# Block statistics summed over partitions by one masked-column product, or by four masked weights

**Profile.** One profiled execution on the slowest core, in us unless ns is written; L12 is line 12 of the kernel. 1 busy time (PEld: TensorE's weight loads), 2 busy tenths in 40 slices (PEclk: granted clock), 3 DMA queues, 4 the chain that ended last, 5 costly groups with the idle time before them and its releaser, 6 DMA issues.

```text
span 734.7 us, 9501 instructions
## 1 busy us (share of the span) xinstructions
PE 705.3 (96%) x3466; PEld 575.1 (78%) x3467; DVE 387.1 (53%) x796; ACT 326.9 (44%) x530; POOL 314.6 (43%) x292
## 2 busy tenths in 40 slices
PE   3999999999999999999999999999999999999995
PEld 2777788778986878787878887788788878878884
DVE  7889657867585237523653564156435535642410
ACT  5877465656643244334432533243444334443310
POOL 5336212102675275427442843573257338541002
PEclk9999999999999999999999999999999999999998
DMA  7436777792352732173246416440834274152013
GB/s 254 73 66 113 142 159 159 165 373 103 79 191 43 257 92 88 35 252 105 76 121 184 143 26 197 118 133 21 257 64 136 71 216 140 41 158 29 4 16 44
DMA packets 56979, 90.83 MB, mean 124 GB/s; under 512 B 8880, under 2 KB 42032, under 8 KB 50784
## 3 DMA queue, kind: packets, MB, share of 16 engines
q1 hardware_dynamic: 45728, 71.64, 31.6%
q0 software_dynamic: 10480, 18.06, 12.8%
q10 hardware_dynamic: 720, 0.46, 0.2%
HBM read 64.11 MB, written 17.63 MB: 111 GB/s over the span
## 4 chain that ended last, share of the span: by engine, by line
PE 83%; DVE 10%; ACT 3%; issue 3%; DMA 1%; POOL 0%; POOLq 0%; DVEq 0%; ACTq 0%
PE bank L1096 20%; PE bank L1097 20%; PE bank L1098 20%; PE bank L950 4%; PE bank L951 3%; PE bank L952 3%; PE bank L1025 3%; DVE w_lo L356 2%; PE bank L972 2%; PE bank L1171 1%; DVE bn L1281 1%; ACT w_hi L351 1%; PE bank L965 1%; DVE xs_parts L1323 1%; DVE mv L1290 1%
## 5 line engine op out<-in xcount | busy, mean ns | idle before, releaser
L1096 PE MATMUL bank<-xT_hi,w_hi 128*128 128x512 f32 (+1 forms) x498 | 188.1, 378 | 0.5 <-DVE h L1575 0.5
L1097 PE MATMUL bank<-xT_lo,w_hi 128*128 128x512 f32 (+1 forms) x498 | 187.7, 377 | 0.0
L1098 PE MATMUL bank<-xT_hi,w_lo 128*128 128x512 f32 (+1 forms) x498 | 187.7, 377 | 0.0
L545 POOL DMA_INDIRECT xg<-xn_rows,block_i x112 | 122.7, 1096 | 96.8 <-DVE bank L1560 62.7
L539 POOL DMA_INDIRECT out_x<-y,dst_i x40 | 74.6, 1866 | 176.3 <-DMA out_x<-y,dst_i 119.4
L1575 DVE TENSOR_TENSOR h<-bank,h 128x512 f32<-128x512 f32 (+1 forms) x64 | 42.2, 660 | 149.2 <-PE bank L1098 148.5
L356 DVE TENSOR_TENSOR w_lo<-w_raw,w_hi 128x2048 fp32r<-128x2048 f32 x46 | 105.2, 2287 | 17.5 <-ACT w_hi L351 17.5
L1096 PEld LDWEIGHTS bank<-xT_hi,w_hi 128*128 128x128 f32 x498 | 93.5, 188 | 18.1 <-DVE h L1575 1.0
L1098 PEld LDWEIGHTS bank<-xT_hi,w_lo 128*128 128x128 f32 x498 | 93.5, 188 | 17.0
L1097 PEld LDWEIGHTS bank<-xT_lo,w_hi 128*128 128x128 f32 x498 | 93.5, 188 | 17.0
L1096 PE MATMUL bank<-w_hi,hT_hi 128*128 128x512 f32 x242 | 94.2, 389 | 0.0
(11 more groups left out here) (209 smaller groups left out, 940.0 us busy)
## 6 DMA issues: line engine op xcount, KB each, us to landing
w_raw<-in_units SPq DMA_DIRECT2D x46, 1024.0 KB, 5.4
joint<-xs_parts SPq DMA_DIRECT2D x64, 128.0 KB, 3.7
out_x<-XT SPq DMA_DIRECT2D x17, 256.0 KB, 3.6
XT<-in_x SPq DMA_DIRECT2D x16, 256.0 KB, 7.1
xn_rows<-xnb SPq DMA_DIRECT2D x16, 256.0 KB, 2.5
raw_front<-in_units SPq DMA_DIRECT2D x2, 1024.0 KB, 9.0
xg<-xn_rows,block_i POOLq DMA_INDIRECT x112, 2.5
gate_row<-gate_rows,gate_i POOLq DMA_INDIRECT x40
```

The source lines that it names most:

```text
L545: pool.indirect_dma_start(out=blocks, out_offset=None, in_=xn_blocks, in_offset=bass.IndirectOffsetOnAxis(ap=index, axis=0)).then_inc(land ...
L1096: pe.matmul(bank, stationary[0], moving[0], start=start, stop=False)
L1097: pe.matmul(bank, stationary[0], moving[1], start=False, stop=False)
L1098: return pe.matmul(bank, stationary[1], moving[0], start=False, stop=stop)
```

**Starting point.**

| | before |
|---|---|
| median of 3 runs | 738.06 us (737.5 to 742.91) |
| profiled execution | 736.52 us, span 734.7 us |
| PE busy | 705.3 us (96%) |
| DVE busy | 387.1 us (53%) |
| ACT busy | 326.9 us (44%) |
| 14 to 30 us: PE, DVE busy | 16.00, 13.16 of 16.00 us |
| 30 to 60 us: PE, DVE busy | 28.69, 27.22 of 30.00 us |
| statistics products of x (L914) | 32 records, from 5.7 to 63.2 us |

**Computes.**

```python
x = x + conv(_ln_c(x), w3, w7, w15, w_mix)   # causal depthwise convs of 3, 7, 15 taps, then a mix of 96 -> 32
t = _to_tokens(x)                            # 2048 tokens of 512
t = t + ffn(_ln_t(t), gate_w, w1, w2, w3)    # 8 experts, top 2, silu-gated, hidden 1024
x = _from_tokens(t, x)
```

**Change tried.** The product of each x block becomes four products, one for each q, with weights `hops[:, q, :]`: `sumq` with all rows cleared but those of partitions with that q. Their moving operand is the 24 columns that `bn_stats` wrote; they land in the same columns of the bank as before. VectorE makes the four `hops` once, ahead of the first block, after a wait for `sumq`; for an x block it no longer does the masked multiplication, nor waits for its own `bn_stats`. `x_join` and everything for the output blocks stay as they are.

```diff
+        hops = at("hops", F_AT + 8 * KB, [P, NQ, P])
...
             def x_moments(r):
 
                 pe.wait_ge(x_spread, r + 1)
-                pe.matmul(B[6 + r % 2][:, 0:NB * NQ * 6], sumq[:], spread[r % 2][:].rearrange("p b q s -> p (b q s)"),
-                          start=True, stop=True).then_inc(x_hop, 1)
+                landing = B[6 + r % 2][:, 0:NB * NQ * 6].rearrange("p (b q s) -> p q b s", b=NB, q=NQ)
+                for q in range(NQ):
+                    ins = pe.matmul(landing[:, q, :, :], hops[:, q, :], bn6[r % 2][:], start=True, stop=True)
+                ins.then_inc(x_hop, 1)
...
                     dve.wait_ge(x_hop, r - 1)
-                spread_moments(XT[r], r % 2).then_inc(x_spread, 1)
+                for b in range(NB):
+                    ins = dve.bn_stats(bn6[r % 2][:, b, :], XT[r][:, b, :])
+                ins.then_inc(x_spread, 1)
...
+            dve.wait_ge(consts, 3)
+            for q in range(NQ):
+                dve.tensor_scalar(hops[:, q, :], sumq[:], maskq[:, q:q + 1], None, ALU.mult)
             x_stats(0)
```

**Forecast.** The prediction took TensorE and VectorE as nearly balanced in the first 65 us, with TensorE bounding every round after the change. Passes 9 us, less slack 3, plus start 1, gave 7 us of loss: 745 us, range 741 to 748.5.

**Effect.** Run time went up by 1.1%.

The changed kernel took 745.15 us (median of 4 runs, 744.97 to 748.54), against 737.87 us of the kernel before (median of 4, 737.5 to 742.91): ratio 1.0106, with an interval of 1.0079 to 1.0133. The profiled execution took 744.98 us, its span is 742.9 us (before 734.7).

What follows compares the result with a forecast made beforehand.

Steps and rivals of the forecast that it cites:

- six more passes cost 0.64 us a block in TensorE's stream: Statistics products of each x block: eight narrow passes take 0.85 us, 0.64 more than the pair now.
- TensorE's slack takes 3 us off the cost: Convolution rounds: TensorE's wait for VectorE, about 0.6 us a round, goes from the cost over five rounds, about 3 us.
- VectorE's saving buys at most that slack: Convolution rounds: dropping masked multiplications shortens VectorE's side by about 0.6 us, but gains at most TensorE's wait.
- TensorE would then bound every round: Rounds of three convolution steps: with the added passes TensorE, no longer waiting for VectorE, sets the time.
- the start loses 1 us, from block 0 and block 2: Start: block 0's passes delay its join, block 2's the first convolution; less the multiplications saved, 1 us of loss.
- the four masks cost nothing: Ahead of the first block: VectorE makes the four masks while it waits for x, at no cost.
- the 9 us: Convolution stream: fourteen of the sixteen blocks stand inside it, at 0.64 us more each, 9.0 us.
- The sum, 9 - 3 + 1 = 7 us: Whole kernel: passes 9 us, less slack 3, plus start 1, a loss of 7 us that nothing later gives back.
- within 1%: Whole kernel: measured time within 1% of the kernel before, chance 0.52.
- slower by over 1%: Whole kernel: measured time over 1% slower than the kernel before, chance 0.45.
- The way to the other side: Convolutions: narrow passes hide under the products' loads and drains, cost nothing, and the slack goes: 3 us less, 735 us.

Runs made afterwards that it cites:

- VectorE's part alone: Changed kernel without the masked multiplication, but with one product of two passes over 96 columns for each x block, as before: 735.42 us, ratio 0.9962.

**Why the prediction held, and where its terms were off.**

The main cause of the 7.3 us that the kernel lost, shown: the six additional passes (records of TensorE, two for each fp32 product) that TensorE makes for each x block. Each block's passes hold TensorE's stream for 0.88 us where they held it for 0.21. With four products for each block while VectorE kept its masked multiplication, a round of three convolution steps lasted 12.54 us, the same as in the changed kernel; with VectorE's multiplication left out and one product of two passes it lasted 10.80 us; before it was 11.40 us. VectorE's saving, 0.60 us a round where TensorE was not loaded, was worth nothing in the rounds beside the passes.

- *That six more passes cost 0.64 us a block in TensorE's stream.* Right, and slightly low: by the starts they cost 0.67. The rounds agree: (12.54 - 10.80) / 3 = 0.58 us a block, and 0.07 more for the 0.21 us a round that TensorE still waited in the kernel with VectorE's part alone. The basis was sound: a product's cost was taken from the spacing of starts, and that of a narrow one from the logits' sixteen passes with 8 columns, 0.106 us each. Passes of 24 columns came at 0.88 / 8 = 0.11 us, passes of 96 columns at 0.21 / 2 = 0.105. Fewer columns did not make a pass cheaper. The Trainium skill, in "TensorE: Matmul & The Clock Gate", section "LDWEIGHTS (loading the stationary operand)", makes a load of weights cost its columns over 1.2 GHz, which for 128 columns is an estimate of 0.107 us by that page; the spacing of the traces agrees with it. That the load is what sets the spacing was not tested by any run here.

- *That TensorE's slack takes 3 us off the cost.* Slack is the time that TensorE had waited for VectorE in the rounds. Right: of the passes' 8.4 us between the products of block 3 and the pause of TensorE late in the convolutions, the kernel before had waited away 3.1 us. But this is not VectorE's saving. The passes fill the slack whether VectorE multiplies or not, as the equal rounds show.

- *That VectorE's saving buys at most that slack.* Right as a bound. Alone it bought most of it and not all: 2.4 of the 3.1 us in that stretch, and 1.8 us in the whole time (735.42 against 737.24 us), as TensorE still waited about 0.2 us a round for a low part. In the changed kernel it bought none of it.

- *That TensorE would then bound every round.* Right: VectorE's wait for the statistics products rose from 4.8 to 18.0 us, and the wait of TensorE's loads of weights for low parts fell from 2.7 to 0.3 us.

- *That the start loses 1 us, from block 0 and block 2.* The size was right, 15.01 - 14.04 = 0.97 us at the first convolution product, but only one of the two causes counted. At the slow pace of the start the eight passes of block 2 hold the stream from 13.31 to 15.01 us, 1.70 us, where two held it for 0.42; they began 0.31 us earlier, since the multiplication was gone: 1.28 - 0.31 = 0.97. The passes of block 0 did delay its join, from 6.59 to 7.18 us, but that cost nothing in the end: when VectorE comes to the statistics of block 2, at 12.32 us before and 12.30 after, nothing of it is left. In between, VectorE's two subtractions for block 0 took 0.76 us, as in every kernel with eight passes there, and 1.72 us in every kernel with two; why, no run shows. With the change for blocks 0 to 2 alone the kernel took 739.31 us, 2.1 us more than before, though the interval of the ratio (0.9996 to 1.0035) includes 1; that product came 1.33 us later, of which 0.34 is that x came later than in the changed kernel (the first `bn_stats` at 4.60 and not 4.26 us). That the four masks cost nothing was right: they start at 2.98 us, and VectorE still waits 0.4 us for x behind them.

- *What was counted twice:* fourteen blocks were put inside the convolution stream, but thirteen stand there; the passes of block 2, 0.64 us, were in the 9 us and in the start.

- *What had no term in the sum:* the twelve convolution products after the first statistics took 5.27 instead of 4.30 us in the profiled executions. The pace of 0.43 us a product, which is 512 columns at 1.2 GHz, lasted through all twelve and into the next statistics passes, which cost another 0.22 us; before, it gave way after seven to 0.24 us, a little over 512 columns at 2.4 GHz. It looked like an effect of the change, and I expected so of the start alone; but with blocks 3 to 15 changed, whose TensorE work up to there is that of the kernel before, they also took 5.26 us, and with blocks 0 to 2 changed 4.61. So this 1.2 us can't be charged to the change on these traces; what sets the length of the slow pace stays open.

- *The sum, 9 - 3 + 1 = 7 us.* Up to the pause the traces have 0.97 for the start, 1.2 for the slow pace, and 8.4 - 3.1 = 5.3 for the stream: 7.5 us. In the same terms the forecast was 1 + 8.3 - 3 = 6.3, and 0.64 for block 2 once more. The mechanism was right, but that the time of 745.15 us came so near to the 745 forecast was luck in part: the block counted twice offset about half of a slow pace that nobody had counted. The ratio, 1.0106 (1.0079 to 1.0133), lies on the border between "within 1%", which had a chance of 0.52, and "slower by over 1%", which had 0.45.

- *The way to the other side,* passes that hide under the convolution's products, would have given 735 us. They hide under nothing: 0.88 us of the stream for eight. The same 735 us was near to what VectorE's part alone took, 735.42 us.

**What to carry to other kernels.**

Before work is moved from a light engine to a full one, price both ends in the stream they stand in: here 0.26 us of VectorE's time for each block, of which TensorE had waited for some 0.2 (0.60 us a round of three), was bought with 0.67 us of TensorE's. The narrow fp32 products here, with full 128-column weights, cost by their passes and not by their columns: four of 24 columns took 0.88 us, one of 96 took 0.21. What a relieved engine can give is at most the wait of the bounding engine for it, and once the bounding engine has more to do, even that is gone.

**What the runs showed of the hardware that I had not expected.**

The length of the slow start of TensorE differs between executions by as much as the loss that was looked for there. The same twelve products of 512 columns took 4.30 to 5.27 us in six traces, one of each kernel, between seven and twelve of them at the spacing of 0.43 us, while the profile's granted clock shows 1.00 throughout. The kernels with the least and with nearly the most, 4.30 (the kernel before) and 5.26 us (only blocks 3 to 15 changed), issue the same instructions on TensorE up to there, and TensorE had begun to work without a break at 13.62 and 13.56 us. That the slow stretch varies from run to run is also what the Trainium skill says in "TensorE: Matmul & The Clock Gate", section "Part 1: The HAM clock gate (the "warmup" mystery)"; these six traces fit that, though none repeats a kernel. Differences of about 1 us at the start can't be read from one trace of each kernel.
